# A decoder layer with routed experts: the table of the first twelve sequences made as soon as they are ranked, and the normalised sequences kept in SBUF for the last sums

## The chip, the cores and the metric

One core of a Trainium2 chip runs one program. The metric is the device time of one execution in microseconds (us); of the kernel before, three runs are given and their median is the time.

## The reference

A decoder layer over 16 sequences of 128 tokens, 256 wide, in float32. Cut to what matters:

```python
x = _layernorm(x + attn(x, ...))             # 16 heads, latent queries and keys, causal
x = _layernorm(x + xattn(x, ctx_2048, ...))  # 32 heads over 8 groups, padding masks
x = _layernorm(x + ffn(x, ...))              # 8 experts, the best 2 for each token

def ffn(x, w_router, w_fc, w_proj):
    logits = x_flat @ w_router
    top_vals, top_idx = top_k(logits, 2)
    probs = softmax(top_vals)
    h = square(relu(einsum('nc,ecd->ned', x_flat, w_fc)))
    y = einsum('ned,edc->nec', h, w_proj)
    return einsum('nec,ne->nc', y, w_tok)    # w_tok: probs at the two experts of each token
```

## The kernel before, in words

**Stages.** After the weights are prepared, a software pipeline (`step(j)` of each engine) handles the sequences: sequence j is in the first attention, j - 2 and j - 3 in the second, j - 4 in the routing. Behind the pipeline stands an order written out by hand for each engine: the rest of sequences 13 to 15, then the experts, then the last sums. Engines run their own list in order and meet through semaphores.

**Second attention.** For each sequence and each of 8 slices of heads: TensorE scores (`xat_scores`, L722), VectorE mask and maximum (`xat_max`, L1864 and L1867), GpSimd subtracts the maximum (`xat_less_max`, L2395), ScalarE exponential (L1299), TensorE transposes (L732), ScalarE copies (L1307), TensorE multiplies by the values (L742). Then the result is unfolded, projected and normalised: `xat_norm` of GpSimd (L2351, L2353) and of VectorE (L1901) gives `x2`, a single buffer. SyncE stores it to `x2_hbm` (L480), TensorE transposes it for the router (`route_T`, L774).

**Routing.** `route_top` finds the two experts of each token, and for each pair of sequences `route_count` and `route_rank` give every token a slot in its expert's list. GpSimd's `route_scatter(i, a)` (L2448) writes the token's number to that slot in `ids_hbm` by an indirect DMA of 128 words. The sequences form two groups, 0 to 11 and 12 to 15, each with its own lists and counts (`base`). For group g, `tables(g)` (VectorE, L1954 to L1977, 15 instructions) works out which expert each tile of 128 tokens belongs to, `load_table(g)` (SyncE, L505) reads the lists back once all scatters of the group have landed, `table_take(g)` (L1983) makes them float, `token_ids(g)` (TensorE, L931) picks them out, and `token_ids_take(g)` (VectorE, L1991 to L2002, 8 instructions) gives the row numbers `src` and `dst`.

**Experts.** There are 46 tiles of 128 tokens, 31 for group 0 and 15 for group 1. For each: GpSimd gathers the rows of `x2_hbm` into one of six buffers (`tile_gather(t)`, L2463, waits until tile t - 6 has been transposed), TensorE transposes (`tile_T`, L893), multiplies (`tile_hidden`, L608 into `sa`), transposes again (`tile_hidden_T`, L904) and multiplies (`tile_project`, L608 into `ob`), with ScalarE and VectorE between, and GpSimd scatters the result to `y_hbm` (`tile_scatter(t)`, L2468).

**Last sums.** For each sequence, SyncE's `load_row(i)` reads `x2_hbm[i]` into `xrow` (L515) and the two results of each token from `y_hbm` into `yrow` (L519), into one of four slots. VectorE adds (`row_add`, L2081 and L2083), takes statistics (L2088 to L2093), GpSimd makes the scale (L2353), VectorE the shift (`row_shift`, L2100), ScalarE the output (`row_norm`, L1427), and SyncE stores it (L523). Rows 0 to 3 wait for every scatter of group 0, rows 12 to 15 for every scatter of group 1.

The order of GpSimd's list around the first gathers is the written one (L2537 to L2572), and of VectorE's the one at L2103 to L2166.

Of the kernel before, what the change touches and what calls it, by code (L numbers as in the profile page):

```python
# [40 lines left out]
NCA = H // HC  # L41
# [21 lines left out]
def decoder_layer(nc, io):  # L63
    with ExitStack() as ctx:
# [131 lines left out]
        x2 = sb("x2", [128, D])  # L196
# [55 lines left out]
        xrow = Pa[:].rearrange("p a (t d) -> p (a t) d", d=D)  # L252
# [187 lines left out]
        def _(sp):  # L440
# [94 lines left out]
            load_table(1)  # L535
            load_row(2)
            load_row(0)
            load_row(1)
            load_row(3)
# [7 lines left out]
            store_row(3)  # L547
            store_row(4)
            load_row(8)
# [9 lines left out]
            store_row(9)  # L559
            store_row(10)  # L560
            load_row(14)
# [11 lines left out]
        def _(pe):  # L573
# [196 lines left out]
            def route_T(i):  # L770
                have(pe, w_x2, i, 1, 1)
                have(pe, w_qkv, i + 2, 1, 1)
                for k in range(KT_D):
                    last = pe.transpose(mb[:, k * 128:(k + 1) * 128], x2[:, k * 128:(k + 1) * 128], ident[:])  # L774
                last.then_inc(r_T, 1)
# [163 lines left out]
            xat_scores(13, 7)  # L939
            mla_probs_T(15, 3)  # L940
            route_logits(12)
            mla_values(15, 2)
            xat_probs_T(13, 5)
            mla_values(15, 3)
            xat_keys_T(14)
            xat_values(13, 3)
            mla_project(15)
            xat_queries_T(14, 0)
            xat_values(13, 4)
# [3 lines left out]
            xat_probs_T(13, 7)  # L953
            xat_scores(14, 1)
            xat_values(13, 5)
            xat_values(13, 6)
            xat_scores(14, 2)
            xat_values(13, 7)
# [4 lines left out]
            xat_probs_T(14, 1)  # L963
            xat_values(14, 0)
            xat_out_T(13)
            xat_values(14, 1)
            xat_probs_T(14, 2)
            xat_project(13)
            xat_values(14, 2)
            xat_scores(14, 5)  # L970
# [3 lines left out]
            xat_scores(14, 6)  # L974
            xat_values(14, 3)
            xat_probs_T(14, 4)
            route_T(13)
            xat_scores(14, 7)
            xat_values(14, 4)
            route_logits(13)  # L980
            xat_probs_T(14, 5)
            xat_keys_T(15)
            xat_values(14, 5)
# [5 lines left out]
            xat_scores(15, 1)  # L989
            xat_values(14, 6)  # L990
            route_count(13)
            xat_values(14, 7)
            xat_scores(15, 2)
            xat_scores(15, 3)
            xat_probs_T(15, 0)
            xat_unfold(14)
            xat_scores(15, 4)
            xat_probs_T(15, 1)
            xat_values(15, 0)
            xat_values(15, 1)  # L1000
            xat_out_T(14)
            xat_scores(15, 5)
            xat_probs_T(15, 2)
            xat_project(14)
            xat_scores(15, 6)
            xat_probs_T(15, 3)
            xat_values(15, 2)
            xat_values(15, 3)
            xat_probs_T(15, 4)
            xat_scores(15, 7)  # L1010
            route_T(14)
            xat_probs_T(15, 5)
            xat_values(15, 4)
            route_logits(14)
            xat_values(15, 5)
            xat_probs_T(15, 6)
            xat_probs_T(15, 7)
            xat_values(15, 6)
# [4 lines left out]
            route_T(15)  # L1023
            route_logits(15)
            route_count(15)
            token_ids(0)
            tile_T(0)
            tile_T(1)
            tile_hidden(0)
            tile_T(2)  # L1030
            tile_hidden(1)
# [44 lines left out]
            tile_hidden_T(11)  # L1076
            tile_project(10)
# [35 lines left out]
            token_ids(1)  # L1113
# [58 lines left out]
            tile_project(34)  # L1172
            tile_T(38)
            tile_hidden_T(35)
            tile_hidden(37)
# [7 lines left out]
            tile_hidden(39)  # L1183
            tile_T(41)
            tile_hidden_T(38)
            tile_project(37)
# [7 lines left out]
            tile_project(39)  # L1194
            tile_T(44)
            tile_hidden(42)
            tile_project(40)
            tile_hidden_T(41)
            tile_hidden(43)
            tile_T(45)  # L1200
            tile_project(41)
            tile_hidden_T(42)
            tile_hidden(44)
            tile_project(42)
            tile_hidden_T(43)
# [9 lines left out]
        def _(act):  # L1215
# [216 lines left out]
            xat_arrange_hi(14)  # L1432
            route_take(12)
            mla_out_take(15, 1)
            xat_exp(13, 5)
            mla_probs_take(15, 3)
            mla_out_take(15, 2)
            wpj_split(0)
            wpj_split(1)
            mla_out_take(15, 3)  # L1440
            xat_exp(13, 6)
            xat_probs_take(13, 5)
            xat_exp(13, 7)
            wpj_split(2)
# [4 lines left out]
            wpj_split(7)  # L1449
            xat_queries_take(14, 0)  # L1450
            xat_probs_take(13, 6)
            xat_queries_take(14, 1)
            xat_probs_take(13, 7)
            xat_exp(14, 0)
            xat_folded_take(13)
            xat_exp(14, 1)
            xat_probs_take(14, 0)
            xat_exp(14, 2)
            xat_probs_take(14, 1)
            xat_out_take(13)  # L1460
            xat_exp(14, 3)
            xat_probs_take(14, 2)
            xat_exp(14, 4)
            xat_x_take(15)
            xat_probs_take(14, 3)
            xat_arrange_hi(15)
            xat_probs_take(14, 4)
            route_take(13)
            xat_exp(14, 5)
            xat_probs_take(14, 5)  # L1470
            route_cast(13)
# [1249 lines left out]
```

## Time and profile before

| | us |
|---|---|
| median of 3 runs (818.21 to 822.62) | 821.3 |
| the profiled execution, its device time | 817.27 |
| the profiled execution, its span | 815.4 |
| TensorE, busy in the span | 674.9 (83%) |
| VectorE | 570.7 (70%) |
| ScalarE | 481.3 (59%) |
| GpSimd | 497.2 (61%) |

The span is from the first to the last instruction, and 1.9 us lie outside it. In the rows of the trace PE is TensorE's matmul, PEld its weight load, DVE VectorE, ACT ScalarE, POOL GpSimd, SP SyncE. "L608" is a line of the kernel, `xg<-x_hbm,src` an output and its inputs by the program's names with buffer numbers left out (`x_hbm` is `x2_hbm`, `x` is `x1` or `x2`, `st` is `st1` or `st2`). Idle time in square brackets is that of the engine just ahead of the instruction, with what ended it.

### The profile page before, as it was taken

To read this page: it belongs to the slowest core of one execution; us is meant where nothing else is said; L and a number is where in the kernel's file an instruction comes from. 1 tells how busy PE (TensorE), PEld (TensorE's weight loads), DVE (VectorE), ACT (ScalarE), POOL (GpSimd) and SP (SyncE) were. 2 spreads that over 40 slices of the span, in tenths; PEclk is the share of its full clock that TensorE was granted. 3 is DMA by queue.
4 is the path that set the end of the run, shared out by engine and by line. 5 is a ranking of instruction groups with operands and counts; after the bars stand their busy time and mean duration, and the time that the engine had idled before them with its cause. 6 is when DMAs were issued, how large, how long until landed. Compare 5 with 4: busy or idle time off the path is not lost.

```text
span 815.4 us, 16365 instructions
## 1 busy us (share of the span) xinstructions
PE 674.9 (83%) x5110; PEld 550.4 (68%) x5110; DVE 570.7 (70%) x1413; ACT 481.3 (59%) x1446; POOL 497.2 (61%) x656
## 2 busy tenths in 40 slices
PE   2727789999999989999999999999977269798650
PEld 2615567777888868878888778888654158777540
DVE  1413558888988879989899888898976525353673
ACT  0402556776777758777778677776856026455441
POOL 0012455776766857768677676786886347777641
PEclk9956999999999999999999999999989569899795
DMA  8430000000000100001000000000000133333564
GB/s 303 160 154 1 14 21 10 13 7 29 21 8 22 26 9 23 7 21 29 7 22 16 21 21 9 21 23 8 15 11 8 20 58 105 107 105 112 184 202 129
DMA packets 35858, 42.48 MB, mean 52 GB/s; under 512 B 8128, under 2 KB 31936, under 8 KB 35136
## 3 DMA queue, kind: packets, MB, share of 16 engines
q1 hardware_dynamic: 30336, 29.37, 11.7%
q0 software_dynamic: 5440, 12.08, 5.5%
q8 instruction: 44, 0.72, 0.4%
q14 instruction: 38, 0.31, 0.2%
HBM read 31.06 MB, written 10.37 MB: 51 GB/s over the span
## 4 chain that ended last, share of the span: by engine, by line
PE 63%; DMA 11%; DVE 8%; POOL 6%; issue 5%; ACT 4%; SPq 1%; ACTq 0%; POOLq 0%; DVEq 0%
PE ob L608 11%; PE qb L608 8%; PE sa L648 6%; PE sx L732 5%; PE sa L608 5%; PE ob L669 4%; PE xo L742 4%; PE sx L722 4%; PE mb L608 3%; DMA pad<-in_padmask 3%; PE qb L637 3%; PE sa L655 3%; PE mb L710 2%; DMA Px<-y_hbm 2%; DMA xT<-in_xT 1%
## 5 line engine op out<-in xcount | busy, mean ns | idle before, releaser
L2395 POOL TENSOR_TENSOR Px<-Px,mxx 128x512 f32<-128x512 f32 x128 | 135.2, 1057 | 92.5 <-DVE mxx L1867 91.6
L1260 ACT ACTIVATE Pa<-Pa,nmx 128x128 f32<-128x128 f32 x256 | 99.5, 400 | 5.0 <-DVE nmx L1809 5.0
L1864 DVE TENSOR_TENSOR Px<-sx,comb 128x512 f32<-128x512 f32 x128 | 87.1, 681 | 5.7 <-PE sx L722 3.2
L1867 DVE TENSOR_REDUCE mxx<-Px 128x4 f32<-128x512 f32 x128 | 87.8, 686 | 4.4
L1307 ACT ACTIVATE PTx<-sx 128x512 f32<-128x512 f32 x128 | 76.4, 597 | 15.9 <-PE sx L732 13.3
L1299 ACT ACTIVATE Px<-Px 128x512 f32<-128x512 f32 x128 | 80.1, 628 | 6.5 <-POOL Px L2395 6.3
L732 PE MATMUL sx<-ident,Px 128*128 128x128 f32 x512 | 79.0, 278 | 2.5 <-ACT Px L1299 1.5
L2389 POOL TENSOR_TENSOR Pa<-Pa,rec 128x512 f32<-128x512 f32 x64 | 66.5, 1040 | 19.6 <-DVE rec L1813 19.6
L648 PEld LDWEIGHTS sa<-KT,QT 128*128 128x128 f32 x512 | 67.4, 196 | 8.3 <-DVE QT L1801 5.3
L648 PE MATMUL sa<-KT,QT 128*128 128x128 f32 x512 | 69.8, 280 | 3.7 <-DVE QT L1801 3.6
L2384 POOL TENSOR_TENSOR Qs<-rcos,rsin 128x256 f32<-128x256 f32 x64 | 46.6, 728 | 40.8 <-DVE rcos L1792 40.4
L1254 ACT ACTIVATE Qs<-qb 128x256 f32<-128x256 f32 x64 | 24.6, 384 | 74.5 <-PE qb L608 74.0
L732 PEld LDWEIGHTS sx<-ident,Px 128*128 128x128 f32 x512 | 62.1, 144 | 9.4 <-ACT Px L1299 3.2
L1801 DVE COPY QT<-qb 128x512 f32<-128x512 f32 x64 | 44.2, 690 | 27.0 <-PE qb L637 25.0
L722 PE MATMUL sx<-KX,QX 128*128 128x512 f32 x128 | 60.4, 472 | 2.3 <-DVE Px L1864 1.5
L2463 POOL DMA_INDIRECT xg<-x_hbm,src x46 | 44.5, 967 | 23.7 <-PE sa L893 13.6
L608 PE MATMUL ob<-VO,OTa 128*128 128x256 f32 x256 | 57.9, 379 | 0.0
L608 PEld LDWEIGHTS ob<-VO,OTa 128*128 128x128 f32 x256 | 48.5, 190 | 7.4 <-ACT OTa L1273 0.2
L1260 ACT ACTIVATION_READ_ACCUMULATOR Pa<-Pa,nmx 128x1 f32 x256 | 50.8, 198 | 0.0
L2008 DVE TENSOR_TENSOR hs<-sa,hre 128x256 f32<-128x256 f32 x46 | 19.5, 423 | 41.4 <-ACT hre L1346 38.0
L608 PE MATMUL sa<-wfch,xth 128*128 x92 | 32.2, 350 | 18.9 <-DVE hs L2008 15.3
L1269 ACT ACTIVATE PTa<-sa 128x512 f32<-128x512 f32 x64 | 37.8, 590 | 14.7 <-PE sa L655 14.7
(245 smaller groups left out, 1924.1 us busy)
## 6 DMA issues: line engine op xcount, KB each, us to landing
Px<-y_hbm SPq DMA_DIRECT2D x16, 256.0 KB, 4.0
stage<-in_wqnT SPq DMA_DIRECT2D x1, 2048.0 KB, 11.5
stage<-in_wo SPq DMA_DIRECT2D x1, 2048.0 KB, 13.1
stage<-in_wfc SPq DMA_DIRECT2D x1, 2048.0 KB, 7.4
stage<-in_wpj SPq DMA_DIRECT2D x1, 2048.0 KB, 12.0
xT<-in_xT SPq DMA_DIRECT2D x16, 128.0 KB, 4.2
x_res<-in_x SPq DMA_DIRECT2D x16, 128.0 KB, 2.0
ctxT<-in_ctxT SPq DMA_DIRECT2D x16, 128.0 KB, 4.5
```

Source lines behind the costliest of these rows:

```text
L608: last = pe.matmul(out, w, m, start=(k == 0), stop=(k == len(terms) - 1))
L648: last = pe.matmul(bank[:, j * 128:(j + 1) * 128], QT[:, j * 128:(j + 1) * 128], KT[:], start=True, stop=True)
L722: pe.matmul(sx[0][:], QX[:, n, :], KX[:, n // HC].rearrange("p g s -> p (g s)"), start=True, stop=True)\
L732: last = pe.transpose(sx[1][:, j * 128:(j + 1) * 128], Px[:, n % NPX, j * 128:(j + 1) * 128], ident[:])
L1260: act.activation(head, head, ACT.Exp, bias=nmx[:, n % 2, j:j + 1], accum_out=sums[:, n % 2, j:j + 1]).then_inc(a_ex, 1)
L1299: act.activation(Px[:, n % NPX, :], Px[:, n % NPX, :], ACT.Exp, scale=XAT_SCALE).then_inc(b_ex, 1)
L1307: act.activation(PTx[:, n % 2, :], sx[1][:], ACT.Copy).then_inc(b_pT, 1)
L1864: dve.tensor_tensor(masked, sx[0][:].rearrange("p (h s) -> p h s", h=HC), comb[:].unsqueeze(1).to_broadcast([128, HC, 128]), ALU.add).then ...
L1867: dve.tensor_reduce(mxx[:, n, :], masked, AX.X, ALU.max).then_inc(w_mx, 1)
L2384: gp.tensor_tensor(Qs[:, :, 0:DR], rcos[:], rsin[:], ALU.add).then_inc(g_rp, 1)
L2389: gp.tensor_tensor(probs, probs, rec[:, n % 2, :].unsqueeze(2).to_broadcast([128, HC, 128]), ALU.mult)\
L2395: gp.tensor_tensor(scores, scores, mxx[:, n, :].unsqueeze(2).to_broadcast([128, HC, 128]), ALU.subtract)\
```

## The change

1. `x2` becomes a buffer of 16 sequences. `xat_norm` no longer waits for the store and the transposes of the sequence ahead.
2. `load_row` reads only `y_hbm`; `row_add` takes the sequence from `x2`, and waits for 16 instead of 32 counts.
3. The gathers of group 0 name only the rows of the first 12 sequences in `x2_hbm`, those of group 1 all 16.
4. The written order is another one on every engine. `tables(0)`, `table_take(0)`, `token_ids(0)` and `token_ids_take(0)` come in the middle of the last sequences, and gathers 0 to 5 between GpSimd's `xat_less_max` of sequence 15; `tile_T(0)` comes right behind `route_T(15)`. The table of group 1 moves too: scatters of sequence 14 behind gathers 9 and 10, both of sequence 15 behind `tile_scatter(0)`, `tables(1)` behind `tile_hidden_low(0)`, `table_take(1)` behind `tile_hidden_low(4)`, `token_ids(1)` behind `tile_hidden_T(11)`.

```diff
-        x2 = sb("x2", [128, D])
+        x2 = sb("x2", [128, B, D])
...
-        xrow = Pa[:].rearrange("p a (t d) -> p (a t) d", d=D)
...
             def store_x2(i):
                 have(sp, w_x2, i, 1, 1)
-                sp.dma_start(x2_hbm[i], x2[:]).then_inc(d_x2, 16)
+                freed(sp, d_x2, i, 16, 16)
+                sp.dma_start(x2_hbm[i], x2[:, i, :]).then_inc(d_x2, 16)
...
                 else:
-                    sp.wait_ge(p_pT, B * NCA)
                     sp.wait_ge(q_pT, B * NCX)
-                sp.dma_start(xrow[:, k, :], x2_hbm[i]).then_inc(c_x[k], 16)
...
             def xat_norm(i):
                 have(dve, g_l2, i, 2, 2)
-                freed(dve, d_x2, i, 16, 16)
-                freed(dve, r_T, i, 1, 1)
-                dve.tensor_scalar(x2[:], r2[:], mv2[:, 0:1], rs2[:], ALU.subtract, ALU.mult).then_inc(w_x2, 1)
+                dve.tensor_scalar(x2[:, i, :], r2[:], mv2[:, 0:1], rs2[:], ALU.subtract, ALU.mult).then_inc(w_x2, 1)
...
             def row_add(i):
                 k = i % NR
-                dve.wait_ge(c_x[k], 32 * (i // NR + 1))
+                dve.wait_ge(c_x[k], 16 * (i // NR + 1))
                 dve.wait_ge(f_v, 3 * group_of(i) + 3)
-                dve.scalar_tensor_tensor(xrow[:, k, :], yrow[:, k, 0, :], pr[:, i, 0:1], xrow[:, k, :], ALU.mult, ALU.add).then_inc(c_a, 1)
+                dve.scalar_tensor_tensor(yrow[:, k, 0, :], yrow[:, k, 0, :], pr[:, i, 0:1], x2[:, i, :], ALU.mult, ALU.add).then_inc(c_a, 1)
...
-                gp.indirect_dma_start(xg[:, t % NG, :], None, x2_hbm.rearrange("i p d -> (i p) d"),
+                gp.indirect_dma_start(xg[:, t % NG, :], None, x2_hbm[0:GROUPS[0 if t < FIRST[1] else 1][1]].rearrange("i p d -> (i p) d"),
...
             xat_less_max(14, 7)
+            tile_gather(0)
+            tile_gather(1)
             xat_less_max(15, 0)
```

**GpSimd, from the middle of sequence 15's second attention to the first tiles.** `Px` is a subtraction of the maximum, `ids_hbm` a scatter of token numbers, `xg` a gather. Before:

```order
L2395 TENSOR_TENSOR Px<-Px,mxx 128x512 x5
L2351 TENSOR_TENSOR ve2<-mv2,ln_eps 128x1
L2353 TENSOR_TENSOR rs2<-ve2,mhalf 128x1
L2411 TENSOR_TENSOR x1b<-x1k,bo 128x256
L2395 TENSOR_TENSOR Px<-Px,mxx 128x512 x2
L2448 DMA ids_hbm<-tok,slotu 32768x1 x4
L2351 TENSOR_TENSOR ve2<-mv2,ln_eps 128x1
L2353 TENSOR_TENSOR rs2<-ve2,mhalf 128x1
L2440 TENSOR_TENSOR slotp<-ohp,slots 128x32
L2448 DMA ids_hbm<-tok,slotu 32768x1 x2
L2463 DMA xg<-x2_hbm,src 128x256 x11
```

Now:

```order
L2391 TENSOR_TENSOR Px<-Px,mxx 128x512
L2459 DMA xg<-x2_hbm,src 128x256 x2
L2391 TENSOR_TENSOR Px<-Px,mxx 128x512
L2421 TENSOR_TENSOR vx<-qkv,zero 128x8x8
L2391 TENSOR_TENSOR Px<-Px,mxx 128x512
L2459 DMA xg<-x2_hbm,src 128x256
L2391 TENSOR_TENSOR Px<-Px,mxx 128x512 x2
L2459 DMA xg<-x2_hbm,src 128x256 x2
L2391 TENSOR_TENSOR Px<-Px,mxx 128x512 x2
L2347 TENSOR_TENSOR ve2<-mv2,ln_eps 128x1
L2349 TENSOR_TENSOR rs2<-ve2,mhalf 128x1
```

Five gathers stand among the subtractions of sequence 15, the sixth behind the last of them.

**VectorE, where the table's 15 instructions stand.** The `Px` and `mxx` rows are `xat_max` of sequence 13. Before, at this place:

```order
L1838 TENSOR_TENSOR qkv<-mb,bqkv 128x384
L1813 RECIPROCAL rec<-sums 128x4
L1864 TENSOR_TENSOR Px<-sx,comb 128x512
L1867 TENSOR_REDUCE mxx<-Px 128x4
L1864 TENSOR_TENSOR Px<-sx,comb 128x512
L1867 TENSOR_REDUCE mxx<-Px 128x4
L1905 MAX topv<-mb 128x8
```

Now, the rows between the first and the last of the table left out:

```order
L1865 TENSOR_REDUCE mxx<-Px 128x4
L1811 RECIPROCAL rec<-sums 128x4
L1950 TENSOR_SCALAR scr<-rows 128x128
L1952 TENSOR_TENSOR scr<-base,scr 128x128
L1955 TENSOR_REDUCE nt<-scr 128x8
L1957 TENSOR_TENSOR scr<-nt,less 128x64
...
L1973 TENSOR_SCALAR pick<-row,own 128x31
L1901 MAX topv<-mb 128x8
L1903 MAX_INDEX topi<-topv,mb 128x8
L1862 TENSOR_TENSOR Px<-sx,comb 128x512
```

They stand ahead of the last maximum of sequence 13, and before they stood behind the last ranks of sequence 15.

**SyncE, the last four rows.** `Px<-y_hbm` is the load of the results, `Pa` that of the sequence, `out_x` a store. Before:

```order
L519 DMA Px<-y_hbm 128x2x256
L523 DMA out_x<-PTa 128x256 x2
L515 DMA Pa<-x2_hbm 128x256
L519 DMA Px<-y_hbm 128x2x256
L515 DMA Pa<-x2_hbm 128x256
L519 DMA Px<-y_hbm 128x2x256
L523 DMA out_x<-PTa 128x256 x5
```

Now:

```order
L517 DMA Px<-y_hbm 128x2x256
L521 DMA out_x<-PTa 128x256
L517 DMA Px<-y_hbm 128x2x256
L521 DMA out_x<-PTa 128x256
L517 DMA Px<-y_hbm 128x2x256
L521 DMA out_x<-PTa 128x256 x5
```

The loads of the sequences are gone, 16 in all, and nothing replaces them.

## Rows read from the trace of the kernel before

**Rows 1.** Windows: length, busy PE, PEld, DVE, ACT, POOL, granted clock, DMA share, GB/s
```profile
575.00:606.00 31.00, 28.01 (x222) 19.30 (x220) 27.94 (x50) 22.07 (x51) 29.27 (x34) 0.94 0.07 17
610.00:627.00 17.00, 14.57 (x132) 9.89 (x132) 13.63 (x30) 11.48 (x23) 10.73 (x14) 0.90 0.03 9
636.50:657.80 21.30, 2.72 (x16) 2.01 (x16) 8.81 (x54) 0.99 (x5) 8.00 (x9) 0.50 0.41 38
657.80:668.50 10.70, 8.12 (x33) 6.56 (x33) 3.08 (x8) 3.17 (x9) 3.78 (x4) 0.50 0.20 60
669.00:760.00 91.00, 75.10 (x552) 68.15 (x551) 39.93 (x117) 45.52 (x138) 69.37 (x72) 0.93 0.38 117
```

**Rows 2.** TensorE in order of time, last transposes of sequence 15 and first tile
```profile
636.52 0.69 PE L774 MATMUL mb<-ident,x 128*128 128x128 f32 x2 [2.62 <-DVE x L1901]
657.84 0.69 PE L893 MATMUL sa<-ident,xg 128*128 128x128 f32 x2 [12.99 <-DMA xg<-x_hbm,src]
```

**Rows 3.** The chain that ended last, the piece ahead of the first tile
```profile
637.68 1.04 PE mb L608 x4
...
647.41 10.38 DMA xg<-x_hbm,src
```

**Rows 4.** VectorE in order of time: two idle spots, first and last of each table piece
```profile
595.28 0.19 DVE L1874 SCALAR_TENSOR_TENSOR den<-mxx,mb 128x32 f32<-128x32 f32 x1 [2.00 <-PE mb L756]
610.91 0.69 DVE L1864 TENSOR_TENSOR Px<-sx,comb 128x512 f32<-128x512 f32 x1 [2.21 <-PE sx L722]
640.93 0.29 DVE L1954 TENSOR_SCALAR scr<-rows 128x128 f32<-128x128 f32 x1
...
643.82 0.22 DVE L1977 TENSOR_SCALAR pick<-row,own 128x31 f32<-128x31 f32 x1
...
644.89 0.25 DVE L1991 TENSOR_SCALAR slotv<-sa,padto 128x31 f32<-128x31 f32 x1 [0.63 <-PE sa L931]
...
646.11 0.26 DVE L2002 TENSOR_TENSOR src<-slotv 128x31 uint32<-128x31 f32 x1
```

**Rows 5.** GpSimd in order of time, from sequence 15 to the last scatter of group 0
```profile
612.40 1.04 POOL L2395 TENSOR_TENSOR Px<-Px,mxx 128x512 f32<-128x512 f32 x1 [4.35 <-DVE mxx L1867]
...
668.64 0.94 POOL L2463 DMA_INDIRECT xg<-x_hbm,src  x1 [1.83 <-PE sa L893]
669.89 1.00 POOL L2448 DMA_INDIRECT ids_hbm<-tok,slotu  x1 [0.30 <-issue]
...
749.23 0.97 POOL L2468 DMA_INDIRECT y_hbm<-r,dst  x1 [0.30 <-issue]
```

**Rows 6.** VectorE in order of time, the square of two tiles at full clock
```profile
687.91 0.42 DVE L2008 TENSOR_TENSOR hs<-sa,hre 128x256 f32<-128x256 f32 x1 [1.12 <-ACT hre L1346]
...
690.06 0.42 DVE L2008 TENSOR_TENSOR hs<-sa,hre 128x256 f32<-128x256 f32 x1 [1.06 <-ACT hre L1346]
```

**Rows 7.** Waits in 690 to 702 us and in 745 to 760 us: total, times, longest
```profile
DVE idf L1983 <- DMA idq<-ids_hbm: 5.6, 1, 5.6
...
DVE Pa L2081 <- DMA Px<-y_hbm: 8.7, 1, 8.7
```

**Rows 8.** Line L1843, the mask of a sequence: duration ns min/median/max
```profile
L1843 DVE SCALAR_TENSOR_TENSOR comb<-pad,ssmask x16: 280/288/3268, 121.5 to 606.3; 128x128 bf16<-128x128 uint8 x16
```

**Rows 9.** SyncE's queue in order of time, loads of rows 11 to 15
```profile
787.95 0.45 SPq L515 DMA_DIRECT2D Pa<-x_hbm  x1
788.43 0.52 SPq L519 DMA_DIRECT2D Px<-y_hbm  x1
...
797.79 0.46 SPq L515 DMA_DIRECT2D Pa<-x_hbm  x1
...
799.54 0.37 SPq L519 DMA_DIRECT2D Px<-y_hbm  x1
```

**Rows 10.** Tiles Px and ids_hbm: DMA to landing, us min/median/max
```profile
DMA to landing us min/median/max: 3.0/4.0/5.2
...
DMA to landing us min/median/max: 1.9/5.9/22.3
```

More of the change, by code:

```diff
@@ L773, in route_T @@
                 for k in range(KT_D):
-                    last = pe.transpose(mb[:, k * 128:(k + 1) * 128], x2[:, k * 128:(k + 1) * 128], ident[:])
+                    last = pe.transpose(mb[:, k * 128:(k + 1) * 128], x2[:, i, k * 128:(k + 1) * 128], ident[:])
                 last.then_inc(r_T, 1)
@@ L1500, in _ @@
             route_take(15)
+            tile_take(0)
+            tile_take(1)
             route_cast(15)
@@ L2118, in _ @@
             xat_max(14, 3)
+            mla_norm(15)
             xat_out_norm(13)
-            mla_norm(15)
             xat_max(14, 4)
-            wpj_split(7)
-            xat_norm_stats(13)
-            xat_max(14, 5)
-            xat_norm(13)
-            xat_bias(15)
-            xat_max(14, 6)
+            xat_max(14, 5)
+            xat_norm_stats(13)
+            xat_max(14, 6)
+            xat_norm(13)
+            table_take(0)
+            xat_bias(15)
+            wpj_split(7)
             xat_max(14, 7)
+            xat_mask(15)
             route_top(13)
-            xat_mask(15)
+            route_hot(13)
             xat_keys(15, 0)
-            route_hot(13)
             xat_keys(15, 1)
+            token_ids_take(0)
             xat_max(15, 0)
             xat_max(15, 1)
+            xat_max(15, 2)
             route_rank(13)
-            xat_max(15, 2)
             xat_max(15, 3)
@@ L2153, in _ @@
             gaps(1)
+            tile_low(1)
             route_hot(15)
             shares(0)
-            shares(1)
-            route_rank(15)
-            tables(0)
-            table_take(0)
-            route_slots(15)
-            token_ids_take(0)
-            tables(1)
-            tile_low(0)
-            tile_low(1)
             tile_square(0)
             tile_low(2)
+            route_rank(15)
+            shares(1)
+            route_slots(15)
             tile_square(1)
@@ L2181, in _ @@
             tile_hidden_low(4)
+            table_take(1)
             tile_square(6)
@@ L2208, in _ @@
             tile_hidden_low(13)
-            table_take(1)
             tile_square(15)
@@ L2522, in _ @@
             mla_norm(15)
+            wpj_split(2)
             xat_less_max(14, 0)
             xat_less_max(14, 1)
+            wpj_split(4)
+            xat_less_max(14, 2)
+            xat_less_max(14, 3)
             xat_keep_values(14)
-            xat_less_max(14, 2)
-            wpj_split(2)
-            xat_less_max(14, 3)
-            wpj_split(4)
+            wpj_split(6)
             xat_less_max(14, 4)
+            xat_less_max(14, 5)
+            xat_norm(13)
             xat_keep_biased(14)
-            xat_norm(13)
-            wpj_split(6)
-            xat_less_max(14, 5)
             xat_keep(15)
+            xat_less_max(14, 6)
             xat_arrange_lo(15)
-            xat_less_max(14, 6)
             xat_less_max(14, 7)
+            tile_gather(0)
+            tile_gather(1)
             xat_less_max(15, 0)
             xat_keep_values(15)
-            route_pick(13)
             xat_less_max(15, 1)
+            tile_gather(2)
             xat_less_max(15, 2)
             xat_less_max(15, 3)
+            tile_gather(3)
+            tile_gather(4)
             xat_less_max(15, 4)
@@ L2547, in _ @@
             xat_norm(14)
+            xat_less_max(15, 6)
             xat_keep_biased(15)
-            xat_less_max(15, 6)
+            route_pick(13)
             xat_less_max(15, 7)
+            tile_gather(5)
             route_scatter(12, 1)
```

225 lines of the change are left out of this document (110 added, 115 removed).

## The prediction

> **What bounds the kernel now.** I read the windows first, then the order of time on TensorE and GpSimd around each hole, then the waits. Four stretches matter.
>
> Up to 636.5 us the attention runs. In 575 to 606 GpSimd is busy 29.3 of 31 us and VectorE 27.9, so neither has much room. In 610 to 627, the second attention of sequence 15, GpSimd is busy only 10.7 of 17 us [rows 1].
>
> Then comes a hole. From 636.5 to 657.8 TensorE works 2.7 us [rows 1]. The reader is to see what it waits for: the transposes of sequence 15 end at 637.21 (636.52 + 0.69), and the first tile starts at 657.84 after 12.99 us of waiting for a gather [rows 2]. The chain there is the router's product, the table on VectorE, and a gather of 10.4 us, issued at 647.41 [rows 3]. The table covers sequences 0 to 11, which were ranked long before; it only stood behind sequence 15.
>
> The tiles follow. From 668.64 to 749.23 GpSimd issues 64 indirect DMAs, the first and last of them in [rows 5]: 80.6 / 63 = 1.28 us each, one beginning as the last ends plus 0.30. A tile needs two, so 2.56 us, while TensorE can make a tile in 2.15 (687.91 to 690.06) [rows 6]. **GpSimd's issue is the floor of the tile stage** until the scatter of tile 30 at 749.23. On that scatter hang the first four rows, for which VectorE waits 8.7 us; a wait of 5.6 us in the middle, for the second table, costs little because GpSimd keeps working through it [rows 7]. Last, from 788 us on, the rows run in rounds of four slots, each of which waits for a load of 4.0 us in the median [rows 10].
>
> **The change, part by part.**
>
> *The start of the tiles.* The table, its read, and gathers 0 to 5 leave the hole, so tile 0 starts behind the transposes of sequence 15: at 637.2 plus whatever the moved work delays the attention. Two things are moved into it.
>
> VectorE gets the 15 instructions of the table, 640.93 to 644.04, 3.1 us, and later the 8 of the token numbers, 644.89 to 646.37, 1.5 us [rows 4]. The second piece stands behind the keys of sequence 15, where VectorE was idle 2.21 us: nothing. The first stands where it is full; the next idle spot is the 2.00 us at 595.28 [rows 4], so 1.1 us is left.
>
> GpSimd gets five gathers among the subtractions of sequence 15, and one behind the last: 6 x 1.28 = 7.7 us. The first two come into the idle 4.35 us ahead of 612.40 [rows 5], but not before the token numbers are there, 1.5 us behind VectorE's keys, so about 611; they end at 613.5, 1.1 late. The other three add 3.8 us to 10.7 of 17 [rows 1]: the room is there on average, not at each spot. Placed one by one between the subtractions they put the last subtraction off by about 2.6 us in all, which I take. The sixth gather and the four scatters behind it hide under the end of sequence 15, where GpSimd waits. Sum: 1.1 + 2.6 = 3.7 us; bounded by nothing (all in idle time) and by 3.1 + 7.7 = 10.8 us (none of it). Tile 0 at 640.9 instead of 657.84: **-16.9 us**.
>
> *The tile stage.* Since GpSimd sets it, everything shifts with its start, and I count its instructions. From gather 10 to scatter 30 it has 65 instead of 64: one more scatter of token numbers falls into the stretch, +1.3. The router's product of sequence 15, 1.04 us [rows 3], and its count, some 0.4, now stand on TensorE between the first tiles: +1.4. The second table moves forward: its last scatter is the fourth instruction behind gather 10, so issued about 16 to 17 us after tile 0; landing takes 5.9 us in the median [rows 10] and the read about 2, so VectorE, which stands at `table_take(1)` after some 20 us, waits until about 25. That is the 5.6 us wait of before [rows 7], moved. GpSimd has eight instructions in hand then, 10 us, and idles 1 us at most: +1.0. The table's own 15 instructions between the first tiles delay TensorE by up to 3 us, which the same lead covers; without the lead they would cost 3.
>
> *The rows' wait.* The 8.7 us are the landing of scatter 30 and the loads. Row 0 is now loaded fourth instead of second, but the loads of the sequences that stood between are gone: I take nothing, within 1 us either way. `xat_norm`'s two removed waits ended none of its idle time: nothing.
>
> *The last rows.* Sixteen loads leave SyncE's queue. Each took 0.45 us and a gap of 0.05. The load of row 11 is issued behind the sequences of rows 10 and 11, row 15's behind those of 14 and 15; the second pair took 797.79 to 798.25 and the stretch up to 799.54 [rows 9]. Two rounds on the path gain 0.9 and 1.3 us. The load itself took 3.0 to 5.2 us [rows 10], and with half as much company I take 0.55 less each for the two. Sum **-3.3 us**, between -1 (the slot, not the queue, is late) and -4.4.
>
> Sum: -16.9 + 1.3 + 1.4 + 1.0 - 3.3 = **-16.5 us**. Against the profiled execution, 815.4 of span and 1.9 around it, that is 800.8. The median of the runs lies 4.0 above that execution, so **804.8 us**.
>
> **The rivals.**
>
> *VectorE and GpSimd lock each other out (the other side).* The mask of a sequence takes 0.288 us in the median and 3.27 us once [rows 8], while GpSimd worked without a gap. If each of the 24 instructions of table, cast and token numbers had to sit out one GpSimd instruction of 1.04 us [rows 5], in the full stretch ahead of 606 us, the attention would end 25 us later: -16.5 + 25 = +8.5, **829.8 us**. It decides from 16.5 / 24 = 0.7 us an instruction. Against it: in most of 16 executions the mask waited for nothing although GpSimd was busy, and GpSimd itself runs dry when VectorE stands. The Trainium skill, "SBUF — State Buffer", Who interferes with whom, says that copies and `tensor_scalar` in a two-port mode, and `tensor_tensor` with both inputs in SBUF while GpSimd reads, block fully against GpSimd, whichever came first having the port. By that rule most of the table's instructions are exposed. The one long mask agrees, the other fifteen leave it open. Chance 0.04.
>
> *The attention pays in full.* The idle time is not where the work lands, and the delay is the bound of 10.8 us: gain 16.5 - 7.1 = 9.4, **811.9 us**. For it speaks that GpSimd and VectorE are both over 90% busy ahead of 606 [rows 1]. Chance 0.12.
>
> *The second table lands late.* Scatters of token numbers have taken up to 22.3 us to land [rows 10], 16.4 over the median. Now VectorE meets this table early. GpSimd would run out of work after its 10 us of lead and stand some 14 us: gain 2.5, **818.8 us**. The long landings came when four such scatters were issued in a row, and two pairs are spread between gathers here. Chance 0.04.
>
> *Everything fits.* The attention ends no later (3.7), GpSimd never runs dry (1.0), the tail gives 4.4 (1.1), and TensorE keeps its higher level: before, it ran the first 10.7 us of tiles at a granted clock of 0.50, which is 1.2 GHz, after a hole with 2.7 us of work in 21.3 [rows 1]. From 657.84 to 668.64, four tiles took 2.7 us each [rows 2, 5]; at 2.15 they would take 2.2 less. Gain 24.5, **796.8 us**. Chance 0.14.
>
> **How the numbers follow.** Forecast 0.66, the rivals 0.04, 0.12, 0.04 and 0.14. The forecast's own bounds (tail 2.3, attention 3.7 below and some 4 above, rows 1) give about 799 to 810. The range reaches to the full payment and a little past it, and to the case where all fits with the rows' wait 1 us shorter and a little of the table's stall gone: **793 to 813 us**. What a measurement can tell from no change is 0.5%, 4.1 us. Faster by more: 0.66 + 0.12 + 0.14 = 0.92. Within: 0.04. Slower: 0.04.
>
> **What would show each step.** In the profile after: the first tile's transposes about 641 us, within 1 us behind the transposes of sequence 15, and no wait of 13 us for a gather; that distance right and both late means the attention paid. GpSimd at 1.28 us an instruction again from about 10 us after tile 0, scatter 30 some 95 us after tile 0 (before: 91.4). VectorE waiting 4 to 7 us for the second read, now about 20 us after tile 0. The wait for the first row again 8 to 9 us. No `Pa<-x_hbm` on SyncE, and from TensorE's last tile to the end some 3 us less. The forecast is wrong if the tile stage is longer than 98 us up to scatter 30, if the table's instructions on VectorE take over 7 us, or if GpSimd idles over 5 us between gather 10 and scatter 30.

## The result, and the profile after

The changed kernel takes 815.57 us (median, 811.36 to 817.93), the kernel before 821.39 on the same chip: ratio 0.9933, 95% interval 0.9906 to 0.9961. It is faster by 0.7%, which is 5.5 us, where 16.5 were forecast, and the time lies above the range of 793 to 813. In the profiled executions the span goes from 815.4 to 812.1 us.

TensorE in order of time, at the end of the attention and at the seventh tile of the changed kernel (start, duration, line, operation; in brackets the idle time before it and what ended it):

```profile
639.31 0.69 PE L772 MATMUL mb<-ident,x 128*128 128x128 f32 x2 [2.62 <-DVE x L1897]
639.79 0.64 PE L891 MATMUL sa<-ident,xg 128*128 128x128 f32 x2
...
659.43 0.69 PE L891 MATMUL sa<-ident,xg 128*128 128x128 f32 x2 [4.28 <-DMA xg<-x_hbm,src]
```

The first tile follows the transposes of sequence 15 at once, at 639.79 against 657.84 [rows 2]: 18.0 us earlier, and the wait of 12.99 us is gone. But tile 6, the seventh, waits 4.28 us for its gather, which had been issued at 640.72. The windows of the tile stage show what comes next (columns as in [rows 1]):

```profile
639.80:660.00 20.20, 14.24 (x76) 12.30 (x76) 10.09 (x44) 6.63 (x21) 12.12 (x13) 0.67 0.85 48
660.00:680.00 20.00, 7.40 (x42) 7.20 (x41) 3.26 (x9) 4.00 (x11) 5.87 (x6) 0.67 0.64 55
680.00:700.00 20.00, 19.65 (x136) 18.54 (x136) 10.20 (x33) 10.98 (x32) 12.88 (x14) 0.86 0.25 80
700.00:748.60 48.60, 45.50 (x339) 40.54 (x338) 22.82 (x63) 26.99 (x84) 37.04 (x38) 1.00 0.32 104
```

From 660 to 680 TensorE works 7.4 us and GpSimd, the engine that should set the pace, 5.9. The DMA engines are busy for 64 to 85% of the time up to 680 while they move 48 and 55 GB/s; later they are busy for 32% at 104 GB/s. The hole of before has come back 20 us further on. The chain that ended last names it, as do VectorE's waits in 640 to 760 us:

```profile
654.39 0.97 POOL ids_hbm L2444
655.36 0.30 issue
655.67 21.02 DMA ids_hbm<-tok,slotu
676.71 2.14 DMA idq<-ids_hbm
```

```profile
DVE idf L1979 <- DMA idq<-ids_hbm: 14.0, 1, 14.0
DVE Px L2077 <- DMA Px<-y_hbm: 9.0, 1, 9.0
```

The last scatter of the second table's token numbers is issued at 655.67 and lands 21.0 us later. VectorE, which now meets that table behind tile 4, stands 14.0 us for it (before: 5.6 us, without harm [rows 7]); TensorE stands behind VectorE, 12.6 us. GpSimd in order of time, from gather 9 to the first issues behind the hole:

```profile
647.76 0.99 POOL L2459 DMA_INDIRECT xg<-x_hbm,src  x1 [1.54 <-PE sa L891]
649.05 1.09 POOL L2444 DMA_INDIRECT ids_hbm<-tok,slotu  x1 [0.30 <-issue]
...
651.80 1.00 POOL L2444 DMA_INDIRECT ids_hbm<-tok,slotu  x1 [0.30 <-issue]
...
654.39 0.97 POOL L2444 DMA_INDIRECT ids_hbm<-tok,slotu  x1 [0.30 <-issue]
655.67 0.96 POOL L2444 DMA_INDIRECT ids_hbm<-tok,slotu  x1 [0.30 <-issue]
...
670.74 0.98 POOL L2459 DMA_INDIRECT xg<-x_hbm,src  x1 [3.83 <-remote]
674.65 0.97 POOL L2464 DMA_INDIRECT y_hbm<-xT,dst  x1 [2.93 <-ACT xT L1364]
682.02 0.98 POOL L2459 DMA_INDIRECT xg<-x_hbm,src  x1 [6.39 <-PE sa L891]
```

Issuing cost the usual 1.28 us a scatter (654.39 to 655.67). What was late is the landing. GpSimd ran dry for up to 6.39 us at a time: from 664.8 to 678.8, while VectorE stood, it issued three transfers more. The scatter of tile 30 comes at 748.62, which is 108.8 us after the first tile; before it was 91.4 [rows 2, 5]. So 17.4 of the 18.0 us won at the start were lost in the tile stage. The amount varies from execution to execution: the kernel of run 8 (rows_reload), which has the same order of work up to there, has its last landing 16.3 us after the issue, waits 11.6 us on VectorE and takes 104.0 us.

### The profile page after: what moved, and what is told of

Its sections match the earlier page's. It is cut to its first block, busy times and chain, and to the rows that moved or that the text cites. A ratio compares the mean times of both kernels' runs of the same rounds, so it can differ in the third digit from the quotient of the medians.

```text
span 812.1 us, 16345 instructions
## 1 busy us (share of the span) xinstructions
PE 678.6 (84%) x5110; PEld 555.6 (68%) x5110; DVE 569.8 (70%) x1413; ACT 480.6 (59%) x1446; POOL 497.3 (61%) x656
## 4 chain that ended last, share of the span: by engine, by line
PE 62%; DMA 12%; DVE 9%; POOL 7%; issue 5%; ACT 4%; SPq 1%; ACTq 0%; POOLq 0%; DVEq 0%
PE ob L606 11%; PE qb L606 8%; PE sa L646 6%; PE sx L730 5%; PE ob L667 4%; PE sa L606 4%; PE mb L606 4%; PE sx L720 3%; PE xo L740 3%; DMA pad<-in_padmask 3%; PE qb L635 3%; PE sa L653 3%; DMA ids_hbm<-tok,slotu 3%; DMA Px<-y_hbm 2%; PE mb L708 2%
## 5 line engine op out<-in xcount | busy, mean ns | idle before, releaser
L2459 POOL DMA_INDIRECT xg<-x_hbm,src x46 | 45.2, 982 | 32.0 <-PE sa L891 15.3
```

## The experiments

There are two theories of those 17.4 us. **Queue**: scatters of token numbers are slow by themselves, some 5 us each one behind the other, and whatever stands behind them (the second table, gathers, scatters of tiles) lands late. **Position**: VectorE and TensorE merely meet the second table too early. Ratios are always against the kernel before, run on the same chip, and differences in us are worked out from the ratios, at 821.4 us for the kernel before. The medians come from several chips and are set against the expectations alone. A stretch of a profile is that of one execution.

**1. Only the readers moved back (late_take).** GpSimd's order is that of the change.

```diff
 (VectorE)  tile_hidden_low(4)
-           table_take(1)
 ...
            tile_hidden_low(13)
+           table_take(1)
 (VectorE)  token_ids_take(1): from behind tile_hidden_low(11) to behind tile_low(23)
 (TensorE)  token_ids(1): from behind tile_hidden_T(11) to behind tile_hidden_T(20)
```

> The changed kernel with GpSimd's order untouched; only VectorE's conversion of the second table, TensorE's product on it and VectorE's offsets made of it go back to the places that they had in the kernel before (VectorE between tiles 14 and 15, TensorE between tiles 19 and 22). Queue theory (each transfer of token numbers holds GpSimd's DMA queue for some 5 us, so that the last of the eight lands 21 us after it was issued whoever reads it): the last landing stays near 676, the 14.0 us wait of VectorE falls under 2, but gathers 6 to 10, which stand in the same queue, stay late, so that TensorE's idle 4.3 us before tile 6 stays; time 804 to 810. Rival, position is all (TensorE and VectorE meet the table too early, and the queue costs nothing else): the forecast of 804.8 or less, and no idle before tile 6. Rival, position is nothing (GpSimd's own order holds the tiles): 815 to 817.

Measured: 0.9857 (0.982 to 0.9894), 11.7 us under before, 6.2 under the change. The time does not tell the theories apart. Taken by the ratio it is 809.7, inside what the queue theory gave; the median of this chip, 803.9 (the kernel before has 817.2 there), is what the rival asked for. And the queue theory's claim on tile 6 failed: it no longer waits for its gather, as the rival had it. But the landings stayed late, and that costs at another place, where the rival had nothing. The chain:

```profile
652.58 1.00 POOL ids_hbm L2444
653.57 0.30 issue
653.88 16.20 DMA y_hbm<-xT,dst
```

The scatter of tile 0's result stands among the token numbers in the queue and lands after 16.2 us. ScalarE, which fills that buffer again for tile 4, waits 2.6 us for it:

```profile
670.16 0.38 ACT L1364 ACTIVATE xT<-ob 128x256 f32<-128x256 f32 x1 [2.59 <-DMA y_hbm<-xT,dst]
```

The table's load, which waits for the last token numbers, is at 672.03, 15.6 us behind their issue at 656.44 (21.0 in the change); nobody waits for it now. From the first tile (640.47) to the scatter of tile 30 (737.54) it takes 97.1 us. That is 11.7 us less than in the profile of the change and 6.9 less than in that of rows_reload, while the ratios give 6.2. So the position of the readers matters, by some 6 to 12 us, as long as the landings are late; that the lateness is the queue's is for the next runs to show.

**2. The scatters spread (spread).** As 1, and on GpSimd:

```diff
 tile_gather(5); route_scatter(12, 1); (12, 0); (13, 1)
-route_scatter(13, 0) behind it, (14, 1) (14, 0) (15, 1) (15, 0) around tile_scatter(0)
+route_scatter(13, 0) (14, 1) (14, 0) (15, 1) (15, 0) behind tile_scatter(1), (3), (5), (7), (9)
```

> As the run before, and on GpSimd the eight transfers of token numbers of the second group are no longer close together: three before gather 6, the others behind tile scatters 1, 3, 5, 7 and 9. Queue theory: the landings come down from 21 to 5 or 6 us each from the fourth on, the gathers land in under 4 us, TensorE no longer idles 4.3 us before tile 6, the scatter of tile 30 comes 93 to 97 us after tile 0, and the time is 801 to 807. If the queue does not matter beyond the table: the same time as the run before, within 1 us. If GpSimd's count of instructions alone sets the tiles: again the same as the run before.

Measured: 0.9838 (0.9806 to 0.9869), inside the range expected, but not told apart from run 1. The last scatter is issued at 684.92 and the table's load follows at 690.18, 5.3 us later, so alone in the queue such a scatter lands in about 5 us. The first tile to scatter 30 takes 96.6 us (642.56 to 739.13). The queue is free, and the gain of the stretch is 0.5 us. A likely reason is that all five spread scatters now take an issue of 1.28 us each where GpSimd sets the pace (it is busy 15.1 to 15.3 of 20 us from 660 on, against 12.0 in 660 to 680 in run 1); run 7 comes back to it. VectorE waits 9.2 us for the table.

**3. Spread, two tiles earlier (spread_earlier).** The five behind tile scatters 0, 1, 3, 5 and 7, `table_take(1)` behind `tile_hidden_low(15)`.

> The changed kernel with the last five transfers of token numbers behind tile scatters 0, 1, 3, 5 and 7 (the spread run had them behind 1, 3, 5, 7 and 9), and the second table's conversion two tiles later (behind the second half's low part of tile 15), so that the 9.2 us for which VectorE waited for the table in the spread run has no reason left: the last transfer is issued near 679 and lands by 685, and the conversion stands near 688. Queue theory: no wait on the table over 1 us, no fall of the granted clock in 680 to 700, and 3 to 5 us under the spread run: 798 to 801. Rival, those 9.2 us were covered, since GpSimd was still 4 tiles ahead and issued without a gap: the same as the spread run within 1.5 us, 802 to 805.

Measured: 0.9781 (0.9747 to 0.9815), 18.0 us under before. VectorE's 9.2 us wait for the table is gone, and the granted clock in 680 to 700 is 0.93 against 0.74 in run 2. The median, 800.7, lies in the range of the first theory and under the rival's. But in the profile the stretch up to scatter 30 is 96.1 us against 96.6, as if the wait had been covered, which is what the rival said. The ratios differ by 4.7 us, with some 3.8 either way, the two profiles by 2.3 us of span, 1.4 of them in the attention. Which of the two is right stays open.

**4. A probe of the transfers by themselves (probe).** Behind the last row of the changed kernel, with the queue otherwise empty, GpSimd issues scatters into tensors that nobody reads and waits for each group. It was run once. The helpers are left out here.

```diff
+gp.wait_ge(c_o, B)
+probe(0, [words(0, 0)]); probe(1, [words(1, 0)]); probe(2, [words(i, 0) for i in (2, 3, 4, 5)])
+probe(3, [lines(0, 0)]); probe(4, [lines(i, 0) for i in (2, 3, 4, 5)])
+probe(5, [rows(0, 0)]);  probe(6, [rows(i, 0) for i in (2, 3, 4, 5)]); probe(7, ...)
```

> The changed kernel with 19 transfers more at its end, behind the last row and with nothing else in GpSimd's queue, into tensors that nobody reads; GpSimd waits for each group. In order: one transfer of 128 token numbers (4 bytes each), another, four in a row; one of 128 lines of 64 bytes, four in a row; one of 128 rows of 1536 bytes, four in a row; then words, rows, words, rows by turns. Queue theory: one transfer of words lands in about 5 us against under 3 for rows of 1536 bytes, and of four in a row each lands about 4 to 5 us behind the one ahead of it, though it is issued 1.3 us behind: the fourth lands 15 us or more after its issue; four transfers of rows land 1.5 to 3 us apart. Rival, the words are slow only beside the kernel's other traffic: alone they land in under 3 us, and four in a row 1.3 us apart as issued. The lines of 64 bytes tell whether it is the 4 bytes that are slow: if so they land as the rows do; if it is the neighbouring addresses, they lie between.

(A row has 256 float32, 1024 bytes, and not the 1536 of the expectation.) GpSimd in order of time (the time in brackets is what it waited for the group ahead; L2668 are words of 4 bytes, L2672 lines of 64 bytes, L2676 rows):

```profile
804.26 0.96 POOL L2668 DMA_INDIRECT q<-tok,slotu  x1 [6.59 <-DMA q<-tok,slotu]
809.63 0.96 POOL L2668 DMA_INDIRECT q<-tok,slotu  x1 [4.41 <-DMA q<-tok,slotu]
810.89 0.96 POOL L2668 DMA_INDIRECT q<-tok,slotu  x1 [0.30 <-issue]
812.15 0.96 POOL L2668 DMA_INDIRECT q<-tok,slotu  x1 [0.30 <-issue]
813.42 0.96 POOL L2668 DMA_INDIRECT q<-tok,slotu  x1 [0.31 <-issue]
826.23 0.96 POOL L2672 DMA_INDIRECT q<-tok,slotu  x1 [11.85 <-DMA q<-tok,slotu]
828.61 0.96 POOL L2672 DMA_INDIRECT q<-tok,slotu  x1 [1.42 <-DMA q<-tok,slotu]
...
834.76 0.96 POOL L2676 DMA_INDIRECT q<-x,slotu  x1 [1.41 <-DMA q<-tok,slotu]
837.40 0.96 POOL L2676 DMA_INDIRECT q<-x,slotu  x1 [1.68 <-DMA q<-x,slotu]
...
843.83 0.96 POOL L2668 DMA_INDIRECT q<-tok,slotu  x1 [1.68 <-DMA q<-x,slotu]
```

One scatter of 128 words takes 5.4 us (804.26 to 809.63) with nothing beside it; the very first, ahead of it, took 7.6. Four in a row take 16.6 us (809.63 to 826.23), 4.15 each: the queue theory's number. The fourth is there 12.8 us after its issue, where the theory had 15 or more. The rival that they are slow only beside other traffic is out. But 128 lines of 64 bytes, sixteen times the data, take 2.4 us alone (826.23 to 828.61) and four of them 6.1 (828.61 to 834.76), which is their issue at 1.26 us plus one landing. Rows of 1024 bytes take 2.6 us alone (834.76 to 837.40) and four of them 6.4 (837.40 to 843.83). So it is not the queue as such that is slow, and not indirect scatters: it is these words. (The group of words and rows by turns is the last, and nothing marks its end.)

**5. What makes the words slow (probe_sizes).** Four scatters a group, same slots, different size and distance; run once, helpers left out.

```diff
+probe(0, [words(q1, 1, i) ...]); probe(1, same); probe(2, [words(q2, 2, i) ...]); probe(3, [words(q4, 4, i) ...])
+probe(4, [words(q8, 8, i) ...]); probe(5, [words(q16, 16, i) ...])
+probe(6, [words(q16 by single words, 1, i, slots * 16) ...]); probe(7, [words(q128 by single words, 1, i, slots * 128) ...])
```

> Again eight groups of four transfers at the end, each group waited for, into tensors that nobody reads, all with the slots of the same four sequences. In order: 4 bytes to neighbouring words (twice), 8 bytes, 16, 32 and 64 bytes to neighbouring places, 4 bytes with 64 bytes from slot to slot, 4 bytes with 512 bytes from slot to slot. From the first probe: 16.6 us for four of 4 bytes, 6.2 for four of 64 bytes. If small writes as such are slow, 4 bytes take 16 us at every stride and the time falls as the size grows. If it is writes to words that share a line of 64 bytes, then 8, 16 and 32 bytes lie between, and 4 bytes with a stride of 64 bytes or more take 6 to 7 us.

The first issue of each group, in order of time:

```profile
800.54 1.03 POOL L2675 DMA_INDIRECT q<-tok,slotu  x1 [2.09 <-ACT far L1713]
...
817.07 0.96 POOL L2675 DMA_INDIRECT q<-tok,slotu  x1 [11.71 <-DMA q<-tok,slotu]
...
833.92 0.96 POOL L2675 DMA_INDIRECT q<-tok,slotu  x1 [12.10 <-DMA q<-tok,slotu]
...
843.46 0.96 POOL L2675 DMA_INDIRECT q<-tok,slotu  x1 [4.79 <-DMA q<-tok,slotu]
...
850.71 0.96 POOL L2675 DMA_INDIRECT q<-tok,slotu  x1 [2.50 <-DMA q<-tok,slotu]
...
856.85 0.96 POOL L2675 DMA_INDIRECT q<-tok,slotu  x1 [1.40 <-DMA q<-tok,slotu]
...
863.00 0.95 POOL L2675 DMA_INDIRECT q<-tok,far  x1 [1.41 <-DMA q<-tok,slotu]
...
869.18 0.96 POOL L2675 DMA_INDIRECT q<-tok,far  x1 [1.44 <-DMA q<-tok,far]
```

The differences are the groups' times: 4 bytes 16.5 and 16.9 us, 8 bytes 9.5, 16 bytes 7.2, 32 bytes 6.1, 64 bytes 6.1, and **4 bytes that stand 64 bytes apart 6.2 us**. The size is not it: the same 4 bytes are fast when they stand 64 bytes apart. 6.1 to 6.2 us is little more than three issues of 1.26 us and the landing of one, so these groups show no cost of their own. What counts is how close to each other the scatter writes. That the border is at 64 bytes, as the expectation has it, is not shown: entries of 32 bytes side by side are as fast as those of 64, and single words were tried at distances of 4, 64 and 512 bytes alone. In the kernel consecutive tokens of an expert get consecutive slots, so words of one scatter are neighbours. (The last group, 512 bytes apart, ends the queue, so nothing marks its end.)

**6. The remedy without moving anything (wide).** Token numbers 16 bytes apart.

```diff
-ids_hbm = nc.dram_tensor("ids_hbm", (2 * E * REG, 1), U32).ap()
+ids_hbm = nc.dram_tensor("ids_hbm", (4 * 2 * E * REG, 1), U32).ap()
-idq = sb("idq", [128, 128], U32)
+idq = sb("idq", [128, 4 * 128], U32)
-act.activation(slotu[...], slotf[...], ACT.Copy)
+act.activation(slotu[...], slotf[...], ACT.Copy, scale=4.0)
-dve.tensor_copy(idf[:], idq[:])
+dve.tensor_copy(idf[:].unsqueeze(2), idq[:].rearrange("p (c w) -> p c w", w=4)[:, :, 0:1])
```

(Shortened; the clearing and the load of the table have four times the bytes, too.)

> The changed kernel, no instruction moved: the token numbers stand 16 bytes apart in HBM in place of 4 (slots times four in the conversion that makes them, a table of four times the size, 64 KB loaded become 256 KB, every fourth word converted), so that 4 and not 16 neighbouring words share a line of 64 bytes. From the probe of sizes: four transfers of 16 bytes to places 16 bytes apart took 7.2 us against 16.5 to 16.9 for 4 bytes to neighbouring words, 1.8 us each against 4.2. Queue theory: the eight transfers of the second group land in under 4 us each, VectorE's wait of 14.0 us for the second table falls to 1 to 4 us (landing 3, the table's load 3 and its conversion), gather 6 is no longer late, and the time is 802 to 808, though no work has changed its place. Rival, the place of the conversion is what costs, whatever the queue: the wait stays over 8 us and the time at 812 or more.

Measured: 792.14 us, 0.9679 (0.9656 to 0.9701), **26.4 us under before** and the fastest of all; the expectation gave 802 to 808. The rival is out: the place of the conversion is the same and the wait is gone but for 2.6 us. The chain at the second table, which has the same place as in the change, and the conversion on VectorE:

```profile
650.00 2.85 DMA ids_hbm<-tok,slotu
652.85 0.02 issue
652.87 2.94 DMA idq<-ids_hbm
```

```profile
655.83 0.31 DVE L1979 CAST idf<-idq 128x128 f32<-128x128 uint32 x1 [2.63 <-DMA idq<-ids_hbm]
```

All eight scatters of the second group, issued from 624 to 650 us, in this trace:

```profile
DMA to landing us min/median/max: 2.4/3.2/4.2
```

The last landing falls from 21.02 to 2.85 us, the load costs 0.8 us more, and the wait falls from 14.0 to 2.6. The first tile to scatter 30 takes 92.9 us (634.13 to 727.03) against 108.8. And the first tile is 5.7 us earlier than in the change, though nothing was moved: the last section says what is known of it.

**7. Wide in three other kernels.** The same edit on late_take, on spread_earlier and on the kernel before.

> The wide table with VectorE and TensorE meeting the second table at their old places (the late_take kernel). Queue theory: over late_take it gains only what late gathers cost there (the stretch from 640 to 680, TensorE's waits ahead of tiles 6 to 8), 3 to 6 us; the landings of token numbers come down from a median of 5.4 us to under 3.5. If late_take had already taken all that there is: the same as late_take within 1.5 us.

> The wide table in the kernel with the spread transfers (spread_earlier). If the spreading had already freed the queue, the two remedies are for the same thing and do not add up: the same within 1.5 us, at best 2 us less from the first table. If they add up by more than 3 us, the queue was still late in the attention part, which the spread did not touch.

> The kernel before with the wide table alone, no instruction moved. There gather 0 was issued at 647.41 and landed 10.4 us later behind six transfers of token numbers, and TensorE stood 13.0 us for it. Queue theory: it lands 3 to 4 us after its issue, tile 0 starts 6 to 8 us earlier, and the time falls by 5 to 8 us. Rival, gather 0 was late for the store of the last sequences, not for its own queue: no gain over 2 us.

wide_late: 0.9701 (0.9675 to 0.9726), 24.6 us under before; first tile to scatter 30 92.9 us, as in wide. Over late_take it gains 12.8 us by the ratios, with some 3.7 either way, and 7.3 us of span between the two profiles, where 3 to 6 were expected. The profiles have 4.2 in this stretch and 5.2 ahead of the first tile, which the expectation had left out. With fast landings it no longer matters where VectorE meets the table, so position cost something only through the queue. spread_wide: 0.975 (0.973 to 0.9771), 20.5 us under before, 2.5 better than spread_earlier and 5.9 worse than wide. The spreading was a remedy for the slow words, and without them it only costs. The stretch up to scatter 30 takes 96.2 us, 3.3 more than in wide; two more scatters than in wide stand behind gather 10, 2.6 us of issue. What the rest of the 5.9 is was not followed up. before_wide: 0.9824 (0.9802 to 0.9847), 14.5 us under before, about twice what was expected. Its first tile on TensorE:

```profile
644.60 0.69 PE L893 MATMUL sa<-ident,xg 128*128 128x128 f32 x2 [5.72 <-DMA xg<-x_hbm,src]
```

The wait ahead of it is 5.7 us against 13.0 [rows 2]: gather 0, issued at 641.43, is there after 3.2 us instead of 10.4 [rows 3]. So more than half of the wait that the early table removes was itself made of slow words. The first tile is 13.2 us earlier, 7.3 of them this wait and the rest in what is ahead of it, where the last subtraction of sequence 15 comes at 618.32 against 625.28.

**8. The last rows (before_kept, rows_reload).** The kept sequences alone on the kernel before, and their removal from the changed one.

```diff
 before_kept, against the kernel before, shortened
-x2 = sb("x2", [128, D])
+x2 = sb("x2", [128, B, D])
-sp.dma_start(xrow[:, k, :], x2_hbm[i]).then_inc(c_x[k], 16)
...
 rows_reload, against the changed kernel, shortened
+sp.dma_start(xrow[:, k, :], x2_hbm[i]).then_inc(c_x[k], 16)
-dve.wait_ge(c_x[k], 16 * (i // NR + 1))
+dve.wait_ge(c_x[k], 32 * (i // NR + 1))
```

> The kernel before with one part of the change alone: all 16 normalised sequences have their own place in SBUF, the last sums read them there, and the 16 loads go; no order of work is touched. If the saving stands by itself: 2.5 to 3.5 us under the kernel before, 818 to 819. If it came only with the other parts of the change: no change within 1 us. The wait that VectorE had on the buffer's store (one buffer for all sequences) also goes; if that wait mattered, over 4 us are gained.

> The changed kernel, but the last sums read the normalised sequences back from HBM into a buffer of their own, as before (16 more loads of 196 KB; the count that the sums wait for doubled). If the kept sequences shorten the last rows by what the forecast has (3.3 us): 3.3 us over the changed kernel, 818 to 819.5. If the loads of the second half alone set the pace and the others were hidden: the same as the changed kernel within 1 us.

(A sequence has 131 KB, and not the 196 of the expectation.) before_kept: 0.9952 (0.9931 to 0.9973), 3.9 us under before with 1.7 either way. rows_reload: 0.9979 (0.9953 to 1.0005), 3.8 us over the change with some 3.1 either way. The profiles show less behind the last tile scatter's issue, where the rows are: 27.4 us in before and 25.7 in before_kept, 27.0 in rows_reload and 24.6 in the change. So the part stands by itself, and its size is 1.7 to 3.9 us by one way of reading or the other.

## Why the prediction was wrong, step by step

- **Start of the tiles, -16.9: right.** 18.0 us measured, first tile at 639.8 for 640.9; the transposes of sequence 15 are 2.8 us later (636.52 to 639.31) for the 3.7 taken, so the rival in which the attention pays 10.8 us is out. The working inside it was only partly right: the last subtraction of sequence 15 was 2.0 us late for the 2.6 taken, and VectorE's table took 5.7 us (575.93 to 581.62) instead of 3.1, still under the 7 that was named as the limit.
- **Tile stage up to scatter 30, forecast 95 us: wrong by 13.8 us**, past the limit of 98. The count of GpSimd's instructions was right: with landings mended the same order takes 92.9 us (wide). **The step that failed is "landing takes 5.9 us in the median"** for the second table's last scatter: it took 21.0. The median is that of scatters that stand alone, most of them; the 15 in 300 to 540 us of the kernel before, over 13 us apart, landed in 4.0 to 6.5. Its four in a row of 626.49 to 630.38 landed so:

```profile
DMA to landing us min/median/max: 8.5/16.2/22.3
```

In the changed kernel four are issued from 629.82 to 633.69 and four more from 649.05 to 655.67, with six transfers of rows between the first four and the last. By the probe's prices (4.15 us for words, 1.6 for rows) that is 42.8 us of queue, and the last would land 17 us after its issue. So the eight account for most of the 21.0; why the landings in the kernel are slower still than in the probe was not shown. "+1.0" was to be about +14.
- **The rival "the second table lands late"** named the mechanism and the 14 us, at a chance of 0.04 and 818.8 us; measured were 815.6. I argued that "two pairs are spread between gathers here". But at most one other issue of 1.3 us stood between two scatters that need 4.15 us each, and the four ahead of them were still in the queue. The row for it was there: 22.3 us as the maximum [rows 10], and gather 0's 10.4 us [rows 3], which I read as the price of a gather and not as that of the six scatters ahead of it.
- **The lead of GpSimd** ("eight instructions in hand") was not there either. While VectorE stood it issued three. That the late landings had used the lead up, by tile 6's gather (4.3 us) and by the tile scatters whose landing ScalarE waits for, is argued from the trace and was not tried by itself.
- **The rows' wait, 0: right** (9.0 us for 8.7). **The last rows, -3.3: about right** (3.9 and 3.8 us by runs 8, 1.7 and 2.4 by their profiles). From the last tile scatter's issue to the end of the span the profiles of before and of the change show 27.4 and 24.6 us, 2.8 less.
- The sum with the one term put right: -16.9 + 1.3 + 1.4 + 14 - 3.3 = -3.5 us; the profiles differ by 3.3. That the two meet so closely is in part luck, for the pieces measured are -18.0, +17.4 (16.7 in this sum) and -2.8.
- The lock of VectorE and GpSimd did not decide, but it shows. Two pieces of the table in the changed kernel:

```profile
578.53 1.05 DVE L1964 TENSOR_TENSOR scr<-first_t,row 1x248 f32<-1x248 f32 x1
579.50 0.98 DVE L1966 TENSOR_TENSOR own<-blk,own 128x1 f32<-128x1 f32 x1
```

Before, with GpSimd idle, they took 0.41 and 0.14 us. Both read two operands from SBUF, and GpSimd was in an operation of 1.29 us from 578.02 and one of 1.21 from 579.27, which ends at 580.48 as the second piece does. The Trainium skill, "SBUF — State Buffer", Who interferes with whom, says that such a `tensor_tensor` contends with a GpSimd instruction that reads SBUF. This trace agrees for five of the table's seven `tensor_tensor`: they took 0.58, 0.62, 0.44, 1.05 and 0.98 us where they had taken 0.29, 0.22, 0.16, 0.41 and 0.14. The other pieces, all but one, kept their time or nearly, and the table grew by 2.6 us in all, a tenth of the rival's 25. The mask of [rows 8] was stretched more often than the median and the maximum tell, too: four more of its sixteen executions took 0.43 to 0.89 us.

## What to carry to other kernels

Before moving work next to a DMA, list what stands ahead of it in the same queue and give each entry its own price: a median landing taken from entries that stood alone says nothing of eight close together. A scatter of single words into a packed table is worth a look in any kernel that sorts or routes: here four bytes at 16 bytes of distance cost a table four times as large and gave 14.5 us on the untouched kernel, more than twice what the whole change gave, and together with it 26.4. And a remedy for a slow resource (spreading the scatters) becomes a cost once the resource is fast, so try the cause first.

## What the runs showed of the hardware

- Indirect scatters of 128 words to neighbouring places: 5.4 us alone, 4.15 us each in a row; with 64 bytes from word to word, or with 32 or 64 bytes for each slot, four of them take 6.1 to 6.2 us, little more than their issue. The Trainium skill, "DMA: Bandwidth & Descriptors", Specifications, says that below 512 bytes the DMA engine reads, modifies and writes. By that alone all groups of 4 to 64 bytes would pay alike, and rows of 1024 bytes less. Here the groups differ by a factor of 2.7 (16.5 against 6.1 us), four of the rows take 6.4 us, no less than four lines of 64 bytes, and the order is by how close the places are. Why this is so (writes to one place waiting for each other would do it) was not shown.
- The words slow down others' transfers as well. The padding mask's load is on SyncE's queue, not on GpSimd's. Its landing in 200 to 600 us, in the changed kernel and then in wide, and the waits for it in the changed kernel (none in wide):

```profile
DMA to landing us min/median/max: 2.9/5.1/7.0
```

```profile
DMA to landing us min/median/max: 2.9/3.5/4.1
```

```profile
  DMA pad<-in_padmask: 4.3, 4
```

The median is 4.6 to 5.2 us in all nine traces with the narrow table and 3.5 in all four with the wide one. VectorE waited four times for the mask in the attention, 4.3 us in all; in the kernel before it was also four times, 4.9 us. In size that is most of the 5.7 us by which wide reaches its first tile earlier; nothing tried it alone. The same page of the Trainium skill, Issuing engines are not separate DMA queues, says that the DMAs of all engines run on the same 16 DMA engines; this trace agrees, in that words on GpSimd's queue take SyncE's load from 3.5 to 5.1 us.
- TensorE's granted clock was 0.67 in 639.8 to 680 us, with 21.6 us of work in 40.2, and 1.00, which is 2.4 GHz, from 700 us on; before, the hole with 2.7 us of work in 21.3 was followed by tiles at 0.50, which is 1.2 GHz [rows 1].
